# Attention over an adjacency matrix: raw norms under the maximum, a split first transfer, and last results on three engines

**Profiler page.** The page is one execution under the profiler, slowest core; times in us unless marked ns, Lnnn a source line. Parts: engine busy times, 40 slices in busy tenths (PEclk is TensorE's granted clock), DMA queues, the critical chain, the costliest instruction groups (busy, mean ns, idle before and its releaser), DMA issues.

```text
span 68.7 us, 1612 instructions; the slowest of 8 cores (67.2 to 68.7 us)
## 1 busy us (share of the span) xinstructions
PE 57.3 (83%) x546; PEld 39.2 (57%) x553; DVE 56.0 (82%) x136; ACT 53.0 (77%) x136; POOL 47.3 (69%) x63
## 2 busy tenths in 40 slices
PE   0099747877999999999998999999999999998400
PEld 0033313252776686678675866877786667797400
DVE  0094639989999989969999499999989999997750
ACT  5148678399789999999798699599999999972000
POOL 5805924739999329899999999999999997000000
PEclk9999999999999999999999999999999999999997
DMA  0877999999999999999971000000000000000022
GB/s 0 261 161 209 288 367 375 305 251 239 344 391 420 336 320 317 322 313 398 346 270 57 0 5 0 0 10 0 0 0 0 0 0 10 0 0 0 0 81 76
DMA packets 3464, 11.11 MB, mean 162 GB/s; under 512 B 384, under 2 KB 640, under 8 KB 3456
## 3 DMA queue, kind: packets, MB, share of 16 engines
q1 hardware_dynamic: 3456, 11.01, 49.4%
HBM read 10.75 MB, written 0.26 MB: 160 GB/s over the span
## 4 chain that ended last, share of the span: by engine, by line
POOL 33%; DVE 15%; PE 15%; issue 14%; DMA 12%; ACT 4%; SPq 1%; DVEq 1%; POOLq 0%; ACTq 0%
DMA y_sb<-y 12%; POOL unit_scale_y L232 10%; POOL unit_y L241 9%; POOL absent L252 9%; DVE w_lo L494 6%; POOL y_fold L247 4%; PE sums L658 4%; PE sums L660 3%; PE sums L661 3%; ACT w_hi L357 3%; DVE scores L487 2%; ACT scores L346 2%; POOL y_scale L257 2%; DVE result L604 1%; DVE v L449 1%
## 5 line engine op out<-in xcount | busy, mean ns | idle before, releaser
L658 PE MATMUL sums<-v,w_hi 128*128 128x129 f16 x128 | 23.4, 220 | 0.7 <-DVE sums L478 0.3
L660 PE MATMUL sums<-v,w_hi 128*128 128x128 f16 x128 | 23.5, 222 | 0.0
L661 PE MATMUL sums<-v,w_lo 128*128 128x129 f16 x128 | 23.3, 218 | 0.0
L494 DVE SCALAR_TENSOR_TENSOR w_lo<-scores,w_hi 128x512 f16<-128x512 f32 x32 | 21.9, 683 | 1.8 <-ACT w_hi L357 1.0
L357 ACT ACTIVATE w_hi<-scores 128x512 f16<-128x512 f32 x32 | 19.1, 598 | 1.3 <-DVE scores L487 1.1
L346 ACT ACTIVATE scores<-scores 128x512 f32<-128x512 f32 x32 | 19.2, 600 | 0.0
L658 PEld LDWEIGHTS sums<-v,w_hi 128*128 128x128 f16 x128 | 12.3, 96 | 3.1 <-issue 0.5
L660 PEld LDWEIGHTS sums<-v,w_hi 128*128 128x128 f16 x128 | 12.4, 97 | 2.7
L630 PE MATMUL scores<-xt_lo,yt_hi 128*128 128x512 f16 x32 | 12.1, 379 | 1.0 <-DVE xt_lo L524 1.0
L661 PEld LDWEIGHTS sums<-v,w_lo 128*128 128x128 f16 x128 | 12.7, 99 | 0.0
L627 PE MATMUL scores<-xt_hi,yt_hi 128*128 128x512 f16 x32 | 12.2, 380 | 0.6 <-DVE yt_lo L445 0.4
(11 more groups left out here) (80 smaller groups left out, 73.2 us busy)
## 6 DMA issues: line engine op xcount, KB each, us to landing
adj<-adj_t SPq DMA_DIRECT2D x16, 512.0 KB, 16.8
y_sb<-y SPq DMA_DIRECT2D x3, 512.0 KB, 12.6
y_sb<-y SPq DMA_DIRECT2D x2, 256.0 KB, 5.8
x_sb<-x SPq DMA_DIRECT2D x1, 256.0 KB, 2.6
out<-result SPq DMA_DIRECT2D x2, 128.0 KB, 1.9
```

The source lines that it names most:

```text
L494: dve.scalar_tensor_tensor(w_lo[:, t % W_SLOTS, :], weights_of(t), PSCALE, w_hi[:, t % W_SLOTS, :], ALU.mult, ALU.subtract).then_inc(lo_re ...
L658: pe.matmul(bank[:, o:o + ACC_W], hi, high, start=(t == 0 and j % PER_BANK == 0), stop=False, skip_group_check=True)
L660: pe.matmul(bank[:, o:o + D], hi, low, start=False, stop=False, skip_group_check=True)
L661: return pe.matmul(bank[:, o:o + ACC_W], lo, high, start=False, stop=(t == MT - 1), skip_group_check=True)
```

**Starting point.**

| what | us |
| --- | --- |
| median of three runs | 70.69 (70.21 to 71.75) |
| the profiled execution, its own time | 70.49 |
| its span, slowest core | 68.7 |
| VectorE busy | 56.0 (82%) |
| TensorE busy | 57.3 (83%) |
| ScalarE busy | 53.0 (77%) |
| GpSimd busy | 47.3 (69%) |

**Reference program.**

```python
h = maximum(layernorm(x), 0)
cos = l2norm(h) @ l2norm(y).T           # l2norm(v) = v / maximum(|v|, 1e-8)
P = softmax(cos + (1 - adj) * -1e10)    # over the 4096 rows of y
out = x + 0.5 * (P @ y) + 0.5 * h
```

**Modification.** Four edits. The maximum is taken over the squared norms without their floor; the floor comes back as a constant column beside the diagonal, and the floored norms of tiles 8 to 15 are computed after the second maximum. The first adjacency transfer (two tiles) becomes two transfers of one tile, each with its own semaphore. One of the products that keep TensorE busy ahead of the spread is left out. At the end, result tile 0 is computed by ScalarE (product) and GpSimd (addition), VectorE does tiles 2, 3 and then 1, and tiles 2 and 3 are stored first.

```diff
-        ymax_diag = sb("ymax_diag", [P, P], bf16)
+        ymax_diag = sb("ymax_diag", [P, P + 1], bf16)
...
-            load_adj(0)
+            sp.dma_start(adj[:, 0:1, :], adj_t[0][:, 0:1, :]).then_inc(first_landed, 16)
+            sp.dma_start(adj[:, 1:2, :], adj_t[0][:, 1:2, :]).then_inc(adj_landed[0], 16)
...
-            for i in range(NT // PER_BANK):
-                tiles = slice(i * PER_BANK, (i + 1) * PER_BANK)
-
-                sp.wait_ge(finished, (i + 1) * PER_BANK)
-                sp.dma_start(out[:, tiles, :], result[:, tiles, :]).then_inc(stored[i], 16)
+            sp.wait_ge(finished, 2)
+            sp.dma_start(out[:, 2:4, :], result[:, 2:4, :]).then_inc(stored[1], 16)
+            sp.wait_ge(finished, 3)
+            sp.wait_ge(pool_finished, 1)
+            sp.dma_start(out[:, 0:2, :], result[:, 0:2, :]).then_inc(stored[0], 16)
...
+            pool.memset(ymax_diag[:, P:P + 1], Y_FLOOR / P).then_inc(consts_ready, 1)
...
             pool.tensor_tensor(residual[:], x_sb[:], half_h[:], ALU.add).then_inc(residual_done, 1)
+            pool.wait_ge(residual_done, 1)
+            pool.wait_ge(weighted, 1)
+            pool.tensor_tensor(result[:, 0, :], weighted_0[:], residual[:, 0, :], ALU.add).then_inc(pool_finished, 1)
...
-                act.activation(ymax_diag[:], ident[:], ACT.Copy, scale=ymax_p[:, 0:1]).then_inc(ymax_diagonal, 1)
+                act.activation(ymax_diag[:, 0:P], ident[:], ACT.Copy, scale=ymax_p[:, 0:1]).then_inc(ymax_diagonal, 1)
...
             act.copy(tiny_row[:], turned[:, 0:ACC_W]).then_inc(tiny_row_done, 1)
+            act.wait_ge(out_weight_done, 1)
+            act.activation(weighted_0[:], sums[0][:, 0:D], ACT.Copy, scale=out_weight[:, 0:1]).then_inc(weighted, 1)
...
             def y_bound(t1):
 
-                dve.wait_ge(y_floored, [f1 >= t1 for _, f1 in FLOOR_GROUPS].index(True) + 1)
-                dve.tensor_reduce(ymax_p[:], floored_y[:, 0:t1], AX.X, ALU.max).then_inc(ymax_reduced, 1)
+                squares_done(t1)
+                dve.tensor_reduce(ymax_p[:], sumsq_y[:, 0:t1], AX.X, ALU.max).then_inc(ymax_reduced, 1)
...
-                dve.tensor_reduce(ymax_all[:], bank[:, 0:P], AX.X, ALU.max).then_inc(ymax_done, 1)
+                dve.tensor_reduce(ymax_all[:], bank[:, 0:P + 1], AX.X, ALU.max).then_inc(ymax_done, 1)
...
-                dve.wait_ge(adj_landed[t // ADJ_STEPS], 16)
+                dve.wait_ge(first_landed if t == 0 else adj_landed[t // ADJ_STEPS], 16)
...
-            y_floor(2)
             y_bound(EARLY_TILES)
             mask(0)
             y_max(sums[0], 0)
+            y_floor(2)
             mask(1)
...
             invert(0)
             weigh(0)
-            finish(0)
             invert(1)
-            finish(1)
             weigh(1)
             finish(2)
             finish(3)
+            dve.wait_ge(weighted, 1)
+            finish(1)
...
-            keep_warm(scores[3], 3)
+            keep_warm(scores[3], 2)
 
             pe.wait_ge(ymax_diagonal, 1)
-            pe.matmul(sums[0][:, 0:P], ones[:], ymax_diag[:], start=True, stop=True).then_inc(ymax_spread, 1)
+            pe.matmul(sums[0][:, 0:P + 1], ones[:], ymax_diag[:], start=True, stop=True).then_inc(ymax_spread, 1)
...
-                    pe.matmul(turned[:, 0:P], ones[:], ymax_diag[:], start=True, stop=True).then_inc(ymax_spread, 1)
+                    pe.matmul(turned[:, 0:P + 1], ones[:], ymax_diag[:], start=True, stop=True).then_inc(ymax_spread, 1)
```

More of the change, by code:

```diff
@@ L127, in build @@
         inverse = sb("inverse", [P, NT])
+        weighted_0 = sb("weighted_0", [P, D])
         out_weight = sb("out_weight", [P, NT])
@@ L139, in build @@
         y_landed = [sem(f"y_landed{i}") for i in range(len(Y_CHUNKS))]
+        first_landed = sem("first_landed")
         adj_landed = [sem(f"adj_landed{i}") for i in range(MT // ADJ_STEPS)]
@@ L165, in build @@
         inverse_done, out_weight_done, finished = sem("inverse_done"), sem("out_weight_done"), sem("finished")
+        weighted, pool_finished = sem("weighted"), sem("pool_finished")
         stored = [sem(f"stored{i}") for i in range(NT // PER_BANK)]
@@ L257, in scale @@
                 pool.tensor_tensor(y_scale[:, i:i + 1], ymax_all[:], neg_half[:, 0:1], ALU.pow).then_inc(y_scale_done, 1)
-            pool.wait_ge(consts_ready, 6)
+            pool.wait_ge(consts_ready, 7)
             pool.tensor_scalar(wall[:], ident[:], WALL, 0.0, ALU.mult, ALU.add).then_inc(wall_ready, 1)
@@ L387, in y_diagonal @@
                 act.wait_ge(ymax_reduced, step + 1)
-                act.activation(ymax_diag[:], ident[:], ACT.Copy, scale=ymax_p[:, 0:1]).then_inc(ymax_diagonal, 1)
+                act.activation(ymax_diag[:, 0:P], ident[:], ACT.Copy, scale=ymax_p[:, 0:1]).then_inc(ymax_diagonal, 1)
             exp_scores(0)
-            act.wait_ge(consts_ready, 6)
+            act.wait_ge(consts_ready, 7)
             y_diagonal(0)
@@ L680, in _ @@
             keep_warm(scores[0], WARM_UP)
-            pe.wait_ge(consts_ready, 6)
+            pe.wait_ge(consts_ready, 7)
             for j in range(NT):
```

**Outcome.** The kernel now needs 0.99% less time.

The changed kernel takes 69.67 us (median of 12 runs, 69.23 to 69.93) where the kernel before took 70.28 us in runs on the same chip. The two medians differ by 0.61 us. The ratio is 0.9901, with a 95% interval of 0.9879 to 0.9923: about 0.70 us, or 1.0%, faster. Ratios compare fast runs only: a run in the slower state that each kernel shows now and then, as one of 78.54 us of the kernel before, counts in a median and not in a ratio.

What follows compares the result with a forecast made beforehand. At the start nothing was taken as full: engines hand one another the bound on y's norms, and an earlier bound carries through the loop. 70.69 - 0.75 (start) + 0.15 (end) = 70.1 us, between 69.3 and 70.9.

Steps and rivals of the forecast that it cites:

- the floor was stretched, and that the maximum in its place would not be: Start of the tile loop: the floor takes 0.94 us, far too long; the maximum can start at 12.43 us if not stretched.
- the second maximum would come 0.85 to 0.9 us earlier: Start of the tile loop: second maximum near 13.5 us instead of 14.40; 0.75 us counted as gain.
- the first adjacency tile might land too late: Masking at the start: needs the first adjacency tile by 12.65 us; the split favours that, but its landing can't be seen.
- no engine waits for transfers later: Tile loop, 12 to 40 us: no engine shown waiting for a transfer, so an earlier bound should carry through.
- the end would lose 0.15 us: Last two microseconds: VectorE done near 66.15 us, second store issued near 66.4 instead of 66.22; 0.15 us lost.
- GpSimd's last addition might stretch the second weights: End of the kernel: GpSimd's addition stretches the second weights as it did the floor, by 0.4 us.
- The rival built on this: Start and end: late adjacency tile, no start gain, second weights stretched 0.4 us; 71.3 us; no separate chance given.

**Why the prediction came out right, and where its steps missed.**

The main cause of the gain is the place of one small VectorE instruction. Before, the floor of eight norms took 0.94 us because it ran beside a GpSimd multiplication and ended with it, and the first bound on the norms of y waited behind it. With the floor alone put back ahead of the maximum the kernel took 70.31 us against 70.37 before the change, ratio 0.9982 (0.9945 to 1.002). With GpSimd's multiplication also made to wait for that floor it took 69.75 us, ratio 0.9891 (0.9857 to 0.9926), and the floor 0.17 us. With only the bound's new order in the kernel before (the maximum over raw norms, the floor as a constant column and the later floor) it took 69.74 us, ratio 0.9936 (0.9892 to 0.998). The Trainium skill, "SBUF — State Buffer", section "Who interferes with whom", says that VectorE and GpSimd share a pair of ports which one instruction holds to its end, that a VectorE tensor_scalar can need it, and that a tensor_reduce on this chip does not. The traces agree: the floor is a tensor_scalar and took 0.94 us beside the multiplication, the maximum is a reduce and took 0.17 us beside it.

Step by step:

- That the floor was stretched, and that the maximum in its place would not be: right.
- That the second maximum would come 0.85 to 0.9 us earlier, of which 0.75 was counted: right in kind, and a little more came. From the last square to its end it is 1.69 us against 2.65, and the first product of the sums came 0.89 us earlier. With the floor put back ahead of the maximum the first of these is 2.52 us, so 0.83 of the 0.96 us is the floor's place.
- That the first adjacency tile might land too late, and the split would help: an allowance that was hardly needed. With the transfer whole again the kernel took 69.55 us, ratio 0.9874 (0.9819 to 0.9928), and one core of eight waited for the tile, 0.67 us. With only the bound's new order, also with a whole transfer, three of eight did, 0.38 to 0.76 us. Four kernels with the split transfer had one such core each, so the split doesn't rule the wait out.
- That no engine waits for transfers later, so the gain would carry through the loop: this step missed. It was read from the slowest core alone, where it held; on two other cores of the same execution GpSimd waited 0.27 and 1.07 us for adjacency tiles. In the changed kernel's profile it waited 0.17 to 1.51 us on every core, and the loop took 46.03 us instead of 45.85 (medians). In four more kernels with the early start the loop was 45.84 to 45.96, so the term put at nothing was worth up to 0.18 us. Whether the earlier start causes such waits stays open: with the floor put back, and so a late start, five of eight cores waited too.
- That the end would lose 0.15 us: not borne out, and the working was wrong. The second store does queue behind the first, as the forecast had it, but at a distance of 0.46 us. The forecast halved a row of 1.12 us for two stores; it covered the gap between them, and one issue takes 0.35 us. VectorE was also done 1.67 us after the start of the first inverse where 1.86 was forecast. The second store was issued 1.90 us after that start, against 1.95 before, not 2.11. What the new end is worth in time stays open: with the old end put back the ratio was 0.9897 (0.9862 to 0.9933), against 0.9901.
- That GpSimd's last addition might stretch the second weights: it did not. They took 0.23 us and were done at 64.15 us, and the addition began at 64.35. (The rival built on this was priced at 71.3 us; its own terms, 70.69 + 0.15 + 0.4, give 71.24.)

So the gain of the sum, 0.6 us, stood near the measured 0.70 us partly by luck: it counted too little at the start, no loss in the loop where one profile has 0.18 us, and a loss at the end where the profiles have a stretch that is 0.15 us shorter. The forecast time, 70.1 us, was 0.43 above the measured 69.67, nearly all of it from the baseline: 70.69 us, the median of three runs, against 70.28, the median of twelve.

The slowest core decides the time, and on one core of eight before the change the multiplication had met a square (1.02 us instead of 0.28) ahead of the floor. There moving the floor helps little. It can happen after the change as well: with the old end put back, one core's last square took 1.12 us beside the multiplication, and its second maximum came as late as with the floor ahead.

**What to carry to other kernels.**

Where a short VectorE instruction ends within a few hundredths of a us of a GpSimd one, compare its length with the same instruction elsewhere (0.94 us against 0.16 here). If it is being held, its length in the profile is not its cost: move it off the path, or move the GpSimd instruction. Here either gave about 1%. Before a gain at the start is carried to the end, read the waits of more than one core and one execution: here the slowest core showed no wait for a transfer where two others did. And taking one held instruction away can let the next one be held: without the floor of the last eight norms VectorE's next instruction took 1.49 us instead of 1.14, and the loop was no shorter.

**What the runs showed of the hardware that was not expected.**

Not only the floor was held. A square on VectorE with both inputs in SBUF took 0.28 us by itself, 1.02 to 1.16 us beside a GpSimd multiplication of 128x512, and up to 0.73 us beside GpSimd's "absent" tiles. The same section of the Trainium skill's "SBUF — State Buffer" says that a VectorE instruction with two SBUF inputs contends with a GpSimd instruction that reads SBUF, which fits these rows. Yet beside GpSimd's power of 128x4 (1.01 us, from 11.22 us in the kernel before) the squares that began at 11.26 and 11.83 us took 0.30 and 0.28 us, not longer than alone. The mask, whose scores lie in PSUM, took 0.69 to 0.70 us whether GpSimd's multiplication ran beside it or not. Nor is it always VectorE that is held: where VectorE's low half of the values, also with two inputs in SBUF, began 0.11 us ahead of GpSimd's addition of 128x512 (32.89 and 33.00 us, in the kernel without the floor of the last eight norms), the addition took 1.77 us instead of 1.26, and where it began 0.17 us ahead of a power of 128x4 (28.13 and 28.30 us in the kernel before), the power took 1.44 us instead of 1.01.
